# Interleaving the matmuls of two half units of y by stationary tile

## The edit

A unit's two halves, of up to 500 columns each, were computed one after the other, four matmuls each, and each half waited for its own bank. Now the eight matmuls are issued together: for each of the four stationary operands, first the columns of the left half, then those of the right one. The order of the four products becomes `hT[0] w_hi`, `hT[0] w_lo`, `hT[1] w_hi`, `hT[2] w_st`. The unit waits once, until VectorE has summed what the bank of its right half held. The counter `y_done` still goes up once per half, at the half's last matmul, which are now the seventh and the eighth. The calls with an odd half do nothing; work that was placed ahead of an odd half now comes after the whole unit.

```diff
+            def unit(n0, u, order, pos, layer_begins=None):
+                _, k = order[pos]
+                size = half(k)
+                wait(pe, summed, bank_free(n0, order, 2 * pos + 1))
+                if layer_begins is not None:
+                    wait_split(pe, layer_begins, (UNIT * k * O + 2 * size - 1) // (2 * O))
+                wide = y_columns(2 * pos % NBANK, k)
+                for n, (left, right) in enumerate(((hT[:, u, 0, :], w_hi[:, :]), (hT[:, u, 0, :], w_lo[:, :]),
+                                                   (hT[:, u, 1, :], w_hi[:, :]), (hT[0:RS, u, 2, :], w_st[0:RS, :]))):
+                    for q in (0, 1):
+                        first = UNIT * k * O + q * size
+                        mm = nc.tensor.matmul(wide[:, q * size:(q + 1) * size], left, right[:, first:first + size],
+                                              start=n == 0, stop=n == 3)
+                        if n == 3:
+                            mm.then_inc(y_done, 1)
+
             def unit_half(n0, u, order, q, layer_begins=None):
-                _, k = order[q // 2]
-                wait(pe, summed, bank_free(n0, order, q))
-                size = half(k)
-                first = UNIT * k * O + (q % 2) * size
-                cols = slice(first, first + size)
-                if layer_begins is not None:
-                    wait_split(pe, layer_begins, (first + size - 1) // (2 * O))
-                y = y_columns(q // 2 * 2 % NBANK, k)[:, (q % 2) * size:(q % 2 + 1) * size]
-                nc.tensor.matmul(y, hT[:, u, 0, :], w_hi[:, cols], start=True, stop=False)
-                nc.tensor.matmul(y, hT[:, u, 1, :], w_hi[:, cols], start=False, stop=False)
-                nc.tensor.matmul(y, hT[:, u, 0, :], w_lo[:, cols], start=False, stop=False)
-                nc.tensor.matmul(y, hT[0:RS, u, 2, :], w_st[0:RS, cols], start=False, stop=True).then_inc(y_done, 1)
+                if q % 2 == 0:
+                    unit(n0, u, order, q // 2, layer_begins)
```

## What the kernel has to compute

```python
e = jnp.stack([tbl_0[ids[:, 0]], ..., tbl_38[ids[:, 38]]], axis=1)      # (512, 39, 16)
h = x0 = e
for W, b in ((W0, b0), (W1, b1), (W2, b2)):
    z = jnp.einsum('bfd,bgd,ofg->bod', x0, h, W) + b[None, :, None]
    h = jax.nn.relu(z)
    xs.append(h)
z = jnp.sum(jnp.concatenate(xs, axis=1), axis=2)
h = jnp.concatenate([z, dense_ctx], axis=1)
h = jnp.maximum(h @ W_top1 + b_top1, 0.0)
h = jnp.maximum(h @ W_top2 + b_top2, 0.0)
y = h @ W_top3
```

## Where the time went without the edit

| | |
|---|---|
| time, median of 3 | 2486.34 us (2484.52 to 2487.48) |
| profiled execution | 2484.71 us, span 2482.7 us |
| busy: TensorE matmuls, weight loads | 2379.8 us (96%), 2080.2 us (84%); 11792 of each |
| busy: VectorE, ScalarE, GpSimd | 1889.5 us (76%), 554.3 us (22%), 1419.0 us (57%) |
| chain that ended last, TensorE's share | 92%; the four matmul lines of y 71% |
| y matmuls (L1001 to L1004) | 2048 each, mean 391, 384, 384 and 384 ns |
| VectorE waited for y | 462.0 us in 311 waits |
| matmul of y waited for VectorE | 12.6 us in 5 waits |
| granted TensorE clock, mean | 0.993 |

### Its profile

The page is one execution under the profiler, slowest core; times in us unless marked ns, Lnnn a source line. Parts: engine busy times, 40 slices in busy tenths (PEclk is TensorE's granted clock), DMA queues, the critical chain, the costliest instruction groups (busy, mean ns, idle before and its releaser), DMA issues.

```text
span 2482.7 us, 45825 instructions
## 1 busy us (share of the span) xinstructions
PE 2379.8 (96%) x11792; PEld 2080.2 (84%) x11792; DVE 1889.5 (76%) x5393; ACT 554.3 (22%) x1316; POOL 1419.0 (57%) x1015
## 2 busy tenths in 40 slices
PE   0699999999999999999997999999999999999999
PEld 0588888888888888888886888888888888888885
DVE  5477777777777777777787878787787787877874
ACT  4222222222222222222224111111111111111111
POOL 6487866888668886666647444344443443434430
PEclk9899999999999999999999999999999999999999
DMA  6343333333333333333345321221212212222110
GB/s 171 84 90 82 77 77 84 76 83 76 81 79 77 82 78 83 75 79 77 77 101 143 78 51 39 50 48 41 51 41 48 51 38 51 46 43 51 40 36 0
DMA packets 422061, 169.76 MB, mean 68 GB/s; under 512 B 145922, under 2 KB 421392, under 8 KB 422009
## 3 DMA queue, kind: packets, MB, share of 16 engines
q1 hardware_dynamic: 417017, 167.96, 30.3%
q0 software_dynamic: 4992, 1.29, 0.6%
HBM read 149.95 MB, written 19.17 MB: 68 GB/s over the span
## 4 chain that ended last, share of the span: by engine, by line
PE 92%; POOL 3%; issue 2%; DVE 2%; DMA 1%; SPq 1%; ACT 0%; ACTq 0%; DVEq 0%; POOLq 0%
PE y_ps L1001 18%; PE y_ps L1002 18%; PE y_ps L1004 18%; PE y_ps L1003 17%; PE zo_ps L988 10%; PE zo_ps L989 5%; PE z_ps L977 3%; POOL area L529 2%; PE z_ps L978 2%; DVE acc L865 1%; POOL po_lo L324 0%; DVE w_st L311 0%; DMA area<-z_turned 0%; POOL area L320 0%; PE xa_ps L965 0%
## 5 line engine op out<-in xcount | busy, mean ns | idle before, releaser
L865 DVE SCALAR_TENSOR_TENSOR acc<-y_ps,x,acc 128x200 f32<-128x200 f32 x4736 | 1653.2, 417 | 473.6 <-PE y_ps L1004 449.8
L1001 PE MATMUL y_ps<-w_hi,hT 128*128 128x500 f32 (+1 forms) x2048 | 800.4, 391 | 16.7 <-DVE acc L865 12.6
L1002 PE MATMUL y_ps<-w_hi,hT 128*128 128x500 f32 (+1 forms) x2048 | 787.4, 384 | 0.0
L1004 PE MATMUL y_ps<-w_st,hT 126*128 126x500 f32 (+1 forms) x2048 | 787.1, 384 | 0.0
L1003 PE MATMUL y_ps<-w_lo,hT 128*128 128x500 f32 (+1 forms) x2048 | 785.8, 384 | 0.0
L535 POOL TENSOR_TENSOR hT<-h_raw,hT 128x128 fp32r<-128x128 f32 x128 | 59.2, 463 | 741.4 <-ACT hT L696 741.4
L1001 PEld LDWEIGHTS y_ps<-w_hi,hT 128*128 128x128 f32 x2048 | 389.7, 190 | 81.3 <-DVE acc L865 14.4
L1003 PEld LDWEIGHTS y_ps<-w_lo,hT 128*128 128x128 f32 x2048 | 385.6, 188 | 71.0
L1004 PEld LDWEIGHTS y_ps<-w_st,hT 126*128 126x128 f32 x2048 | 386.2, 189 | 70.1
L1002 PEld LDWEIGHTS y_ps<-w_hi,hT 128*128 128x128 f32 x2048 | 390.2, 191 | 58.3
L324 POOL TENSOR_TENSOR po_lo<-area,po_hi 117x1280 fp32r<-117x1280 f32 x127 | 378.6, 2981 | 27.5 <-ACT po_hi L704 27.0
(11 more groups left out here) (89 smaller groups left out, 1267.7 us busy)
## 6 DMA issues: line engine op xcount, KB each, us to landing
area<-z_turned SPq DMA_DIRECT2D x384, 195.0 KB
area<-x_turned SPq DMA_DIRECT2D x64, 409.5 KB
z_turned<-z_turn SPq DMA_DIRECT2D x512, 28.0 KB, 1.6
h_raw<-z_turned SPq DMA_DIRECT2D x128, 64.0 KB
h_raw<-z_turned SPq DMA_DIRECT2D x384, 21.0 KB
area<-w_dram SPq DMA_DIRECT2D x38, 200.0 KB
near_out<-x_turned SPq DMA_DIRECT2D x128, 58.5 KB
area<-w_dram SPq DMA_DIRECT2D x114, 65.6 KB
```

What stands on the lines that cost most here:

```text
L865: nc.vector.scalar_tensor_tensor(out=to, in0=part, scalar=scale, in1=to if f >= 2 else zo_sb[:, u, f * O:(f + 1) * O], op0=ALU.mult, op1=A ...
L1001: nc.tensor.matmul(y, hT[:, u, 0, :], w_hi[:, cols], start=True, stop=False)
L1002: nc.tensor.matmul(y, hT[:, u, 1, :], w_hi[:, cols], start=False, stop=False)
L1004: nc.tensor.matmul(y, hT[0:RS, u, 2, :], w_st[0:RS, cols], start=False, stop=True).then_inc(y_done, 1)
```

## Timing with the edit

New time over old: 1.0469, so slower.

The changed kernel takes 2602.5 us (median of 4 runs, 2602.09 to 2604.7) against 2486.5 us: ratio 1.0469, 95% interval 1.0456 to 1.0481. It is 116 us slower.

The account below looks back on a forecast made before the run. TensorE sets the pace, VectorE close behind (1.81 against 1.70 us a unit). Late starts of 0.5 us and twice 0.15 us, about 0.8 us for 128 samples, give 102 us; less overlap, 2486 + 94 = 2580 us, between 2510 and 2640 us.

Parts of the forecast that it names:

- Slower, by the hand-over: Layers' y matmuls: TensorE starts units later, waiting on VectorE; about 0.8 us for each of 128 samples; slower 0.83.
- the loop over two units: Mid-sample: 1.36 us to seventh matmul, 0.52, updates 1.70 (0.07 more), about 0.1 back: 3.75 against 3.62 us; 0.07 us lost per unit.
- No saving from repeated stationary tiles: y matmuls: every weight load stays, as the diff was read, and a 500-column matmul keeps its 0.226 us.
- the strongest way to the other side: Repeated stationary tiles save 0.018 us on 5120 matmuls, 92 us; with waits of some 40 us, about 2435 us; faster 0.12.
- The start of a pass: After a sample's end, VectorE has the last unit and a 0.37 us sum; the next sample's first unit starts 0.5 us late.
- The later units: After the late first unit of a sample, two later units start 0.15 us late each.
- the hand sum: Waits followed from the ten outer tiles on: 0.5 us, then two of 0.15 us, about 0.8 us a sample.
- the layer 0 matmuls absorb what is left: Outer and layer 0 matmuls absorb the rest of the delay, beyond about 0.8 us for each of 128 samples.
- some overlap: Allowance on the whole kernel's loss: 102 us becomes 94 us.

## Afterwards

### Why the prediction was right, and which terms were too small

**The main cause of the measured outcome.** The change made the kernel 116 us slower (2602.5 against 2486.5 us) because a unit is handed to VectorE late and its two PSUM banks are claimed early, both at once, so that TensorE waits for VectorE 3.6 times a pass (460 waits of its weight loads, 5 before). With VectorE's updates from the third field on cut to half their columns, which leaves 36 of the 460 waits, the two orders of matmuls took 2480.8 and 2486.1 us: 5 us apart in place of 116 us. With the changed order kept and only the wait for the right bank moved behind the first matmul, 57 us came back (2545.9 us).

**Slower, by the hand-over.** The prediction said that TensorE sets the pace with VectorE close behind, that the loop over two units (seventh matmul, 0.52 us to VectorE, five updates, 0.1 us back) would grow to 3.75 us against 3.62 us of matmuls, and that this would cost about 0.8 us a pass (the prediction says "sample") and 94 us in all, 2580 us. That is what happened: in the middle of a pass of layer 2 the first matmuls of units two apart are 3.70, 3.80 and 3.80 us apart (from 1903.77, 1905.59 and 1907.47 us), and the loss is 0.91 us a pass. Neither part does it alone: claiming both banks at once in the old order took 2502.9 us; handing the left half over after the seventh matmul, with each bank claimed just before its own first matmul, took 2494.5 us. Only together do they cost 116 us; that each had left the other's slack in place is the reading that fits, by the sums of 3.75 and 3.62 us.

**No saving from repeated stationary tiles.** The prediction expected every weight load to stay and a matmul of 500 columns to keep its 0.226 us. The changed kernel has 11792 weight loads, as before, and a pair without a wait takes 0.46 us, so the strongest way to the other side (92 us saved, about 2435 us) did not occur. With nearly all waits gone the changed order was no faster than the old one, 2486.1 against 2480.8 us.

**The start of a pass.** Forecast 0.5 us late, measured 0.50 us (units 6 and 7 with the gap behind them take 3.82 us, before 3.32 us).

**The later units: the term that was too small.** A pass has eight units, 0 to 7. The prediction gave units 0 to 5 two waits of 0.15 us, 0.3 us in all; they lost 0.42 us. Its own loop, 0.07 us too long for each unit, would have given 0.42 us for the six; the sum did not use it. The step that failed is the assumption that a wait costs nothing until it passes the time at which the next matmul would start. In steady work the weight load of a matmul begins with the matmul before it, 0.226 us ahead (loads from 1902.64 us for the pair that starts at 1902.87 us). In the changed kernel at 1907.47 us the record of the matmul starts exactly on time, 0.45 us after the pair before it (from 1907.02 us), yet its weight load could begin only then, and the pair takes 0.56 us in place of 0.46 us (the next begins at 1908.03 us). At 1905.56 us a load begins 0.03 us ahead of its matmul, which is on time too, and the pair takes 0.52 us (1905.59 to 1906.11 us). A load that begins 0.12 us ahead costs nothing:

```profile
1929.40 0.31 PEld L1003 LDWEIGHTS y_ps<-w_hi,hT 128*128 128x128 f32 x2
1929.52 0.61 PE L1003 MATMUL y_ps<-w_hi,hT 128*128 128x500 f32 x2
...
1929.97 0.61 PE L1003 MATMUL y_ps<-w_lo,hT 128*128 128x500 f32 x2
```

So a wait that opens in the last 0.1 us before the matmul's time, too late for the load, costs up to 0.1 us, and one that opens later costs 0.1 us more than its delay; the hand sum took the first kind as met in time. This is read from the trace; no run tried it by itself. The Trainium skill, TensorE: Matmul & The Clock Gate, section "Architectural detail: the array is 16× 32×32, not 1× 128×128", says that TensorE's queue can pull weight loads ahead of matmuls in flight; the trace agrees, by those 0.23 us, and shows that a wait in front of the load takes them away.

**Layer 1.** The prediction took one figure for all 128 passes and held that the layer 0 matmuls absorb what is left. The total is the same there (0.93 us), but partly for a reason that the sum did not have: VectorE's sum for layer 0, 0.35 us, stands between its updates, and the next claim starts TensorE 0.2 us late (at 660.56 us, 0.65 us after the pair before it in place of 0.45 us). The prediction has no reason why the two layers' totals should agree; that part of its fit is luck.

**The allowance.** The prediction then took 8 us off for "some overlap" (102 to 94 us). Nothing gave that back: 0.91 us in 128 passes is 116 us, all of the loss.

### What to carry to other kernels

When two engines pass buffers to each other and are nearly equally loaded (here 1.81 us against 1.70 us a unit), count the loop: from the claim of a buffer through the hand-over and the other engine's work back to the next claim, against what the buffers cover. Grouping work to reuse an operand lengthens it at both ends, since the first piece is finished later and the last piece's buffer is claimed earlier; look first whether the operand's reload costs anything, which it did not here, as the loads ran under the matmuls. If the grouping is wanted all the same, put each buffer's wait right before its own first use: that one line was worth 57 us, half of the loss. And price a steady stretch by its loop, not by the few waits that a walk finds.

### What the runs showed of the hardware that was not expected

- A wait in front of a matmul that begins on time can still cost up to 0.1 us, as its weight load lost its head start: with no lead the first pair of a unit takes 0.56 us (1907.47 to 1908.03 us), with 0.03 us of lead 0.52 us (1905.59 to 1906.11 us), and with 0.12 us of lead 0.45 us (1929.52 to 1929.97 us), as other pairs do.
- Five matmuls in eight with the stationary tile of the one before them, and output banks that alternate, changed neither the number of weight loads nor the distance of matmuls (0.45 to 0.46 us for two of 500 columns in both kernels).
- Updates of 100 columns in place of 200 still took 0.25 us each, against 0.34 us (five in 1.24 us; 28 in 9.55 us): half the columns took off only a quarter of the time.
